# The last output projections and layer norm inside the last attention head, and one tile for both remainders of gate and up

### What does this kernel compute?

```python
def _layernorm(x, axis=-1, eps=1e-05):
    m = jnp.mean(x, axis=axis, keepdims=True)
    v = jnp.var(x, axis=axis, keepdims=True)
    return (x - m) / jnp.sqrt(v + eps)
...
    def _L0_attn_b_ref(x, Wq, bq, Wk, bk, Wv, bv, Wo, bo):
...
        q = (x @ Wq + bq).reshape(b, h, t, dh)
        k = (x @ Wk + bk).reshape(b, t, h, dh).transpose(0, 2, 3, 1)
        v = (x @ Wv + bv).reshape(b, t, h, dh).transpose(0, 2, 1, 3)
        logits = jnp.einsum('bhtd,bhds->bhts', q, k) * scale
        mask = jnp.triu(jnp.full((t, t), -jnp.inf, dtype=x.dtype), k=1)
        weights = jax.nn.softmax(logits + mask, axis=-1)
        out = jnp.einsum('bhts,bhsd->bhtd', weights, v)
        out = out.transpose(0, 2, 1, 3).reshape(b, t, h * dh)
        return out @ Wo + bo
...
        def _ghost_linear(x, idx, lut):
            w = lut[idx]
            return jnp.einsum('bsh,oh->bso', x, w)
        gate = _ghost_linear(x, gate_idx, lut)
        up = _ghost_linear(x, up_idx, lut)
        h = jax.nn.silu(gate) * up
        return _ghost_linear(h, down_idx, lut)
    x = L0_attn_a_x
    x = x + _L0_attn_a_ref(_layernorm(x, axis=-1), L0_attn_a_W_in, L0_attn_a_conv_w, L0_attn_a_conv_b, L0_attn_a_W_x, L0_attn_a_W_dt, L0_attn_a_b_dt, L0_attn_a_A_log, L0_attn_a_D, L0_attn_a_W_out)
    x = x + _L0_ffn_ref(_layernorm(x, axis=-1), L0_ffn_lut, L0_ffn_gate_idx, L0_ffn_up_idx, L0_ffn_down_idx)
    x = x + _L0_attn_b_ref(_layernorm(x, axis=-1), L0_attn_b_Wq, L0_attn_b_bq, L0_attn_b_Wk, L0_attn_b_bk, L0_attn_b_Wv, L0_attn_b_bv, L0_attn_b_Wo, L0_attn_b_bo)
    x = x + _L0_ffn_ref(_layernorm(x, axis=-1), L0_ffn_lut, L0_ffn_gate_idx, L0_ffn_up_idx, L0_ffn_down_idx)
    return x
```

### Which lines change?

Two things are changed. First, the output projection of the last pair of heads for token tiles 0 to 5 (units O 0 to 2) and the layer norm of tiles 0 to 3 (statistics, normalisation, and new units N of four transposes each) move into steps 4 to 7 of the last head; the normalisation of tiles 4 and 5 follows the last weighted sum; the transposes of these tiles, the fourth projection, and the layer norm of the last two tiles stand between the gate-up tiles of the first token half of the second feed-forward. For this the last head's transposed probabilities take a V buffer in every second pair of steps, the low gate-up weights are loaded four weighted sums earlier, and GpSimd splits the last W_o four steps earlier. Second, in both feed-forwards the remainder of gate (48 columns) and that of up (48) become one tile of 112 rows with six matmuls, the up rows starting at partition 64; it is the last tile of the first token half and the first of the second half. The weight arrays get 1392 columns in place of 1376.

```diff
+GATE_UP = 1392
...
+    UP_AT, FULL = P // 2, (FM - 1) * P
+    assert GATE_UP == 2 * FULL + UP_AT + FREM and FREM <= UP_AT
...
-        BW = INTER // 2
+        BW = GATE_UP // 4
...
+        late_units = {4: [("O", NP - 1, 0)], 5: [("O", NP - 1, 1)], 6: [("N", 0)], 7: [("O", NP - 1, 2), ("N", 1)]}
+        last_units = {0: ("N", 2), 1: ("O", NP - 1, 3), 4: ("N", 3)}
+
+        def turned_home(s):
+            return v2[0] if s % 2 and s >= NH * NT // 2 - 4 else pT[s % 2]
 
         def step_units(n):
             h, i = divmod(n, NT)
@@ -372,19 +380,20 @@
                     units.append(("O", r - 1, t))
                 if st >= NT and r + 1 < NP:
                     units.append(("V", r + 1, t))
+            if h == NH - 1:
+                units += late_units.get(i, [])
...
-        last_units = [("O", NP - 1, t) for t in range(NT // 2)]
         all_units = list(first_units)
         units_at = {}
         for n in range(NH * NT):
             units_at[n] = step_units(n)
             all_units += units_at[n]
-        all_units += last_units
+        all_units += last_units.values()
         unit_no = {u: k for k, u in enumerate(all_units)}
-        hi_no = {u: k for k, u in enumerate(u for u in all_units if u[0] in "KV")}
+        hi_no = {u: k for k, u in enumerate(u for u in all_units if u[0] in "KVN")}
...
         loop_jobs.append(NH * NT // 2 - 1)
+        loop_jobs += last_units.values()
...
                 if f == 1 and i == 1:
-                    e.wait_ge(pv_made, NH * NT // 2)
+                    e.wait_ge(pv_made, NH * NT // 2 - 4)
...
+        def f_tile(k):
+            n, m = divmod(k, FM)
+            return n, (m - n) % FM
+
+        def up_made(k, m):
+            if m == FM - 1:
+                return psum[UP_AT:UP_AT + FREM, f_slot(k)]
+            return psum[:, f_slot(k) + 1]
...
             Q = 2 * FM
-            n, m = divmod(k, FM)
+            n, m = f_tile(k)
             if sides[0] == 0:
                 if k == 0:
                     e.wait_ge(ld["wgu"], 32 * (f + 1))
                 if k >= 3:
                     e.wait_ge(f_mult, Q * f + k - 2)
-                if m == 0:
+                if k % FM == 0 and f == 0:
                     e.wait_ge(ln_lo, 4 * (2 * f + 1) + 2 * n + 2)
+                if k % FM == 0 and f == 1:
+                    e.wait_ge(unit_done, unit_no[("N", 2 * n + 1)] + 1)
             for g in sides:
-                mm = product(e, psum[0:MW[m], f_slot(k) + g], [
-                    (cut(wgu, slice(None), kt, slice(g * INTER + m * P, g * INTER + m * P + MW[m])),
+                at, rows = (g * FULL + m * P, P) if m < FM - 1 else (2 * FULL, UP_AT + FREM)
+                if g and m == FM - 1:
+                    continue
+                mm = product(e, psum[0:rows, f_slot(k) + g], [
+                    (cut(wgu, slice(None), kt, slice(at, at + rows)),
                      cut(xnT, slice(None), kt, slice(n * BANK, (n + 1) * BANK))) for kt in range(KD)])
             if sides[-1] == 1:
                 mm.then_inc(gu_made, 1)
...
+                    for m in (f_tile(n * FM + t)[1] for t in tiles)],
...
+                if f == 1 and k in last_units:
+                    pe_unit(e, last_units[k])
...
+        def pe_unit(e, u):
+            k = unit_no[u]
+            acc = psum[:, unit_bank(k)]
+            wait_unit_bank(e, k)
+            if u[0] == "N":
+                e.wait_ge(ln_xn, NT * 3 + 2 * u[1] + 2)
+                turn_tokens(e, acc, u[1]).then_inc(unit_made, 1)
+                return
...
+                if a == NP - 1:
+                    e.wait_ge(oT_lo, 8 * a + 4 + b + 1)
+                elif b == 0:
+                    e.wait_ge(oT_lo, 8 * (a + 1))
...
+                pT_pair = turned_home(s)
...
-            for t, u in enumerate(last_units):
-                unit(u)
-                if t >= 2:
-                    turn_normed(e, 3, t - 2)
-            turn_normed(e, 3, 2)
-            turn_normed(e, 3, 3)
...
+        def act_unit(e, u):
+            if u[0] == "N":
+                e.wait_ge(unit_made, unit_no[u] + 1)
+                src, dst = normed_views(psum[:, unit_bank(unit_no[u])], u[1])
+                nc.scalar.activation(dst[0], src, ACT.Copy).then_inc(unit_hi, 1)
+                return
...
-            act_layer_norm(e, 3)
             act_ffn(e, 1)
...
-        def dve_layer_norm(e, L, ready, residual=lambda i: None):
-
-            for g in range(NT // 2 + 2):
-                if g < NT // 2:
-                    residual(2 * g)
-                    residual(2 * g + 1)
-                    ln_statistics(e, L, g, ready)
-                if 1 <= g <= NT // 2:
-                    ln_normalise(e, L, g - 1)
-                if g >= 2:
-                    turned_low(e, L, g - 2)
+        def last_statistics(e, g):
+            ln_statistics(e, 3, g, lambda i: (unit_done, unit_no[("O", NP - 1, i // 2)] + 1))
...
+                if f == 1 and k in last_units:
+                    dve_unit(e, last_units[k])
+                if f == 1 and k == 1:
+                    last_statistics(e, 3)
+                if f == 1 and k == 2:
+                    ln_normalise(e, 3, 3)
...
+        def dve_unit(e, u):
+            k = unit_no[u]
+            acc = psum[:, unit_bank(k)]
+            if u[0] == "N":
+                e.wait_ge(unit_hi, hi_no[u] + 1)
+                src, dst = normed_views(acc, u[1])
+                nc.vector.tensor_tensor(dst[1], src, f32(dst[0]), ALU.subtract).then_inc(unit_done, 1)
+                return
...
+                if n == (NH - 1) * NT + 5:
+                    ln_normalise(e, 3, 0)
...
+                if p in (4, 5, 7):
+                    last_statistics(e, (4, 5, 7).index(p))
+                if p == 6:
+                    ln_normalise(e, 3, 1)
             value_lo(NH * NT - 1)
-            dve_layer_norm(e, 3, lambda i: (unit_done, unit_no[("O", NP - 1, i // 2)] + 1),
-                           lambda i: None if i % 2 else unit(("O", NP - 1, i // 2)))
+            ln_normalise(e, 3, 2)
...
-                if st in (12, 13):
+                if r + 1 < NP and st in (12, 13):
                     split("wo", r, st - 12)
+                if r + 1 == NP and st in (8, 9):
+                    split("wo", r, st - 8)
+                p = n - (NH - 1) * NT
+                if p in (4, 5, 7):
+                    pool_rstd(e, 3, (4, 5, 7).index(p))
+            pool_rstd(e, 3, 3)
...
+    full = INTERMEDIATE // P * P
+    between = np.zeros((gate.shape[0], P // 2 - INTERMEDIATE % P), gate.dtype)
+    both = np.concatenate([gate[:, :full], up[:, :full], gate[:, full:], between, up[:, full:]], axis=1)
     parts = []
-    for k in range(0, gate.shape[0], P):
-        for t in (gate, up):
-            parts += [t[k:k + P, c:c + half] for c in range(0, INTERMEDIATE, half)]
+    for k in range(0, both.shape[0], P):
+        parts += [both[k:k + P, c:c + half] for c in range(0, GATE_UP, half)]
```

More of the change, by code:

```diff
@@ L198, in decay_at @@
             return psum[:, 4 + j] if j < CT else decay[j % 3]
-        late = (top - 4 * (KD * 2 * INTER + FM * DM) * 2 - 64) // 32 * 32
+        late = (top - 4 * (KD * GATE_UP + FM * DM) * 2 - 64) // 32 * 32
         assert late >= shared
@@ L206, in hybrid_block @@
         fw = cursor(late)
-        wgu = fw.pair("wgu", [P, KD, 2 * INTER])
+        wgu = fw.pair("wgu", [P, KD, GATE_UP])
         wdn = fw.pair("wdn", [P, FM, DM])
@@ L241, in hybrid_block @@
             "p (c t) -> p c t", c=NH) for i in range(2)]
-        wgu_dram = [nc.dram_tensor(f"wgu_dram{i}", [P, KD, 2 * INTER], F32, kind="Internal").ap() for i in range(2)]
+        wgu_dram = [nc.dram_tensor(f"wgu_dram{i}", [P, KD, GATE_UP], F32, kind="Internal").ap() for i in range(2)]
         wdn_dram = [nc.dram_tensor(f"wdn_dram{i}", [P, FM, DM], F32, kind="Internal").ap() for i in range(2)]
@@ L330, in hybrid_block @@
         for kt in range(KD):
-            for g in range(2):
-                for c in range(0, INTER, BW):
-                    builds.append((wgu_dram, (slice(None), kt, slice(g * INTER + c, g * INTER + c + BW)), P, BW))
+            for c in range(0, GATE_UP, BW):
+                builds.append((wgu_dram, (slice(None), kt, slice(c, c + BW)), P, BW))
         for m in range(FM):
@@ L415, in unit_bank @@
                 return k % 6
-            if k < len(first_units):
-                return 4 + k % 4
-            return last_units.index(u)
+            return 4 + k % 4
         def wait_unit_bank(e, k):
@@ L620, in turn_normed, with turn_tokens @@
                 e.wait_ge(ln_lo, 4 * L + g - 1)
+            turn_tokens(e, psum[:, 6 + g % 2], g).then_inc(ln_turned, 1)
+        def turn_tokens(e, acc, g):
             for t in range(2):
                 for k in range(KD):
-                    mm = e.transpose(psum[:, 6 + g % 2, (2 * t + k) * P:(2 * t + k + 1) * P],
+                    mm = e.transpose(acc[:, (2 * t + k) * P:(2 * t + k + 1) * P],
```

(128 more changed lines are left out.)

### What does the profiler show before the change?

One profiled execution on the slowest core, in us unless ns is written; L12 is line 12 of the kernel. 1 busy time (PEld: TensorE's weight loads), 2 busy tenths in 40 slices (PEclk: granted clock), 3 DMA queues, 4 the chain that ended last, 5 costly groups with the idle time before them and its releaser, 6 DMA issues.

```text
span 879.1 us, 16344 instructions
## 1 busy us (share of the span) xinstructions
PE 815.6 (93%) x6056; PEld 706.3 (80%) x6056; DVE 643.3 (73%) x1115; ACT 522.1 (59%) x993; POOL 462.8 (53%) x516
## 2 busy tenths in 40 slices
PE   5999789889889999998999999999999999997898
PEld 4666678679777778877999999998999989996676
DVE  6989999999887566566766667766666766665644
ACT  6868999999864121045656566565655655554222
POOL 3521999989982513435565455555546555432100
PEclk9999899999999999999999999999999999999999
DMA  7663611211101201751101111101111001202100
GB/s 253 203 201 119 242 50 52 64 48 45 43 23 60 84 0 51 273 216 48 37 2 49 37 49 37 32 18 37 50 37 49 13 25 49 77 1 80 51 25 25
DMA packets 29742, 62.77 MB, mean 71 GB/s; under 512 B 2688, under 2 KB 15776, under 8 KB 29152
## 3 DMA queue, kind: packets, MB, share of 16 engines
q1 hardware_dynamic: 29664, 61.72, 21.2%
HBM read 47.92 MB, written 13.80 MB: 70 GB/s over the span
## 4 chain that ended last, share of the span: by engine, by line
PE 64%; DVE 11%; ACT 9%; POOL 8%; issue 6%; DMA 1%; SPq 0%; POOLq 0%; DVEq 0%; ACTq 0%
PE psum L313 19%; PE psum L314 18%; PE psum L315 18%; POOL weighted L1985 7%; PE psum L994 6%; ACT decay L1215 4%; ACT scaledT L1234 2%; DVE mask L1453 2%; DVE neg_max L1749 1%; PE psum L639 1%; PE psum L981 1%; DVE oT_lo L1769 1%; ACT probs L1337 1%; ACT oT_hi L1354 1%; DVE stats L1420 1%
## 5 line engine op out<-in xcount | busy, mean ns | idle before, releaser
L1882 POOL TENSOR_SCALAR probs<-probs,row_inv 128x128 f32<-128x128 f32 (+7 forms) x128 | 96.8, 756 | 182.3 <-DVE row_inv L1755 182.1
L1985 POOL TENSOR_TENSOR weighted<-states,rows 128x512 f32<-128x512 f32 x128 | 155.4, 1260 | 5.8 <-DVE states L1608 5.0
L1348 ACT ACTIVATE pT_hi<-psum 128x512 fp32r<-128x512 f32 (+1 forms) x192 | 87.3, 489 | 100.5 <-PE psum L994 100.4
L1337 ACT ACTIVATE probs<-psum,neg_max 128x128 f32<-128x128 f32 (+7 forms) x128 | 95.1, 743 | 24.0 <-DVE neg_max L1749 19.8
L1763 DVE TENSOR_TENSOR pT_lo<-psum,pT_hi 128x512 fp32r<-128x512 f32 (+1 forms) x192 | 100.5, 551 | 11.3 <-ACT pT_hi L1348 10.1
L1749 DVE TENSOR_REDUCE neg_max<-psum 128x1 f32<-128x128 f32 (+7 forms) x128 | 95.5, 747 | 7.7 <-PE psum L981 7.3
L732 PE MATMUL psum<-ident,scaledT 128*128 128x128 f32 x496 | 80.2, 286 | 17.1 <-DVE states L1608 10.8
L1215 ACT ACTIVATE decay<-dt,aneg 128x512 f32<-128x512 f32 x124 | 88.8, 716 | 5.3 <-DVE states L1608 5.3
L994 PE MATMUL psum<-ident,probs 128*128 128x128 f32 x576 | 85.5, 275 | 6.7 <-DVE pT_lo L1763 5.8
L313 PE MATMUL psum<-pT_hi,v_hi 128*128 128x256 f32 x320 | 89.8, 281 | 1.6 <-DVE pT_lo L1763 1.6
L315 PE MATMUL psum<-pT_hi,v_lo 128*128 128x256 f32 x320 | 90.0, 281 | 0.0
(11 more groups left out here) (199 smaller groups left out, 2244.7 us busy)
## 6 DMA issues: line engine op xcount, KB each, us to landing
rows<-bc_dram SPq DMA_DIRECT2D x33, 256.0 KB, 3.2
xn<-q_dram SPq DMA_DIRECT2D x16, 512.0 KB, 4.2
idx<-in_indices SPq DMA_DIRECT2D x8, 688.0 KB, 5.6
wq_raw<-in_Wq SPq DMA_DIRECT2D x8, 512.0 KB, 4.0
q_dram<-qstage SPq DMA_DIRECT2D x1, 4096.0 KB, 13.3
q_dram<-qstage SPq DMA_DIRECT2D x1, 3072.0 KB, 12.6
wgu_hi<-wgu_dram SPq DMA_DIRECT2D x2, 1376.0 KB, 6.5
wgu_lo<-wgu_dram SPq DMA_DIRECT2D x2, 1376.0 KB, 8.5
```

The costliest lines, as they stand in the source:

```text
L1337: nc.scalar.activation(dst, src, ACT.Exp, bias=neg_max[:, h, i:i + 1], accum_out=row_sum[:, h, i:i + 1]).then_inc(exp_done, 1)
L1985: nc.gpsimd.tensor_tensor(weighted[c], state(j), rows[s % 3][:], ALU.mult).then_inc(weighed, 1)
```

### What were the times without the change?

| | |
|---|---|
| median of 3 runs | 880.71 us (880.02 to 883.88) |
| profiled execution, its own time | 880.9 us |
| its span in the trace | 879.1 us |
| TensorE busy | 815.6 us (93%) |
| VectorE busy | 643.3 us (73%) |
| ScalarE busy | 522.1 us (59%) |
| GpSimd busy | 462.8 us (53%) |
| mean granted TensorE clock | 0.988 |

### What was expected?

The prediction took TensorE to be bound by a wait chain through VectorE between attention and the second feed-forward. Its terms, 9.3 + 2.8 + 1.3 - 0.8 = 12.6 us less, gave 868 us, range 863 to 873.

### Did it help?

The kernel now needs 1.1% less time.

| | before | after |
|---|---|---|
| median | 881.97 us (880.02 to 883.88, 4 runs) | 872.13 us (871.31 to 872.96, 4 runs) |
| ratio to the kernel before | | 0.9892, 95% interval 0.9873 to 0.991 |
| span of the profiled execution | 879.1 us | 869.5 us |

The medians are 9.8 us apart, the two spans 9.6. Cut at the same events, the traces show where the 9.6 us come from. Each number is the distance between the starts of two instructions (the last row: to the end of the span).

The account below looks back on a forecast made before the run.

Parts of the forecast that it names:

- the joint tile: Both feed-forwards: six matmuls fewer per token half win 2.8 us in the second and about 1.3 us in the first.
- The removed gap and the slow clock: Between last weighted sum and second feed-forward's first gate matmul: about 14.3 us removed, plus 1.2 us of slow clock.
- The moved work in the last head: Last head of attention: 36 matmuls and 8 transposes, 5.6 us, partly in idle places, make it 3.5 us longer.
- The other course that the forecast named: Last head: VectorE's order lengthens every step by 2 us, second feed-forward waits too; 16 us return, about 881; slower 0.02.
- The work between gate-up tiles: Second feed-forward: the fourth projection and two groups of transposes between gate-up tiles give back 2.7 us.
- VectorE's extra work in the first token half of the second feed-forward: There VectorE has 3.8 us more work than before, taken to cost 0.8 us.

### Why was the prediction right, but for the joint tile?

**The main cause: the chain between attention and the second feed-forward is gone.** Before, 14.24 us lay between the start of the last matmul of the last weighted sum and that of the first gate matmul; VectorE's residual sums, statistics, normalisations and low halves stood between them. After, they are 0.11 us apart. That is 14.13 us won; 4.5 us came back in other stretches, 3.48 of them in the last head, which leaves the measured 9.6. With the projections and the layer norm moved and the joint tile left out, the kernel took 871.75 us, as good as the whole change's 872.13; with the joint tile alone it took 879.97, 1.45 us below the kernel before and a ratio of 0.9987 (0.9973 to 1.0001) to the kernel before.

**The removed gap and the slow clock, 14.3 and 1.2 us: right.** Before, 14.24 us lay in the gap, and the first six gate matmuls took 2.58 us together, 0.43 each, with a mean granted clock of 0.66 from 820 to 825. After, the first six take 1.44 us, the first tile's twelve matmuls 0.24 us each from start to start, and no slow clock is in that stretch: 1.14 us less.

**The moved work in the last head, forecast at 3.5 us: right, at 3.48.** The forecast put 36 matmuls and 8 transposes in, 5.6 us of TensorE's time, and let idle places take a part of it. TensorE's timelines bear this out. From the seventh row maximum of the last head to the end of attention, TensorE waited for VectorE for 1.60 and 1.63 us before:

```profile
798.74 0.95 PE L994 MATMUL psum<-ident,probs 128*128 128x128 f32 x7 [1.60 <-DVE pT_lo L1763]
804.30 0.39 PE L313 MATMUL psum<-pT_hi,v_hi 128*128 128x256 f32 x1 [1.63 <-DVE pT_lo L1763]
```

After, it waited for 0.16, 0.28 and 0.43 us:

```profile
801.02 0.95 PE L1030 MATMUL psum<-ident,probs 128*128 128x128 f32 x7 [0.16 <-DVE pT_lo L1804]
806.09 0.36 PE L316 MATMUL psum<-wo_hi,oT_hi 128*128 128x256 f32 x1 [0.28 <-DVE oT_lo L1810]
808.62 0.36 PE L316 MATMUL psum<-v_hi 128*128 128x256 f32 x1 [0.43 <-DVE res L1773]
```

So 2.36 us of the moved work lie in former idle time, and the head is longer by the rest. The other course that the forecast named, with every step of the head held up by VectorE's new work, did not come: 0.87 us of waiting are all that is left there. Where they come from shows in the chain of waits of the kernel after (start, duration, what):

```profile
797.81 0.48 DVE oT_lo L1810
798.29 0.66 DVE stats L1457 x2
798.95 0.22 DVE mean_var L1460 x2
799.17 1.11 DVE neg_max L1790
800.28 0.61 DVE pT_lo L1804
800.88 0.14 issue
801.02 0.95 PE psum L1030 x7
...
807.10 0.68 DVE v_lo L1804
807.79 0.70 DVE res L1773
808.49 0.14 issue
808.62 0.36 PE psum L316
```

The statistics of the first tokens, 0.88 us of VectorE's time, stand ahead of the last row maximum and of a low half that the transposes at 801.02 wait for; the second projection's matmuls, 1.5 us of work from 799.19, do not wait for them, so that TensorE lost only 0.16 us there. The residual sum of the third projection (0.70 us) stands between the last low half and the last weighted sum, which takes over the third projection's PSUM bank: TensorE lost 0.43 us. The Trainium skill states in "PSUM — Partial Sum Buffer", section "Engine vs sequencer instructions", that VectorE's queue is strictly first in, first out. The trace agrees: the mask matmul that completes the scores of the last row maximum started at 798.54 and took 0.23 us, and the row maximum started only at 799.17, where the mean and variance ended. That TensorE's own work makes up the 3.48 us, and VectorE's order less than a microsecond, is read from these traces and was not tried in a kernel of its own.

**The work between gate-up tiles, forecast at 2.7 us: 2.14.** The projection takes 1.42 us, but a group of four transposes only 0.36 from its start to the next matmul. The forecast took the 0.66 us that the rows show as its duration, and durations of pipelined matmuls overlap.

**The joint tile, forecast at 2.8 us in the second and 1.3 in the first feed-forward: this step failed.** It held that TensorE, busy for 5.00 of 5.00 us, sets the pace, so that every matmul taken away is time won. In the second feed-forward the joint tile won 1.41 us beside the moved layer norm (56.57 without, 55.16 with it) and 1.52 us alone. In the first, it won nothing in the kernel after: 70.17 us, 69.99 without it and 69.89 before the change. Two other kernels with the same order of tiles (the joint tile alone, and the change with the last layer norm one place earlier) took 69.17 and 69.15 us there, 0.7 less than before the change, with less time at a low clock; one trace of each does not say which is the rule. VectorE does three operations of about 0.69 us per tile, 2.0 to 2.1 us together, for a joint tile as for a full one. A full tile costs TensorE 2.8 us and a joint one 1.4, so around the joint tiles the pace goes over to VectorE. In the kernel after, the second token half of the second feed-forward waits 1.59 us for VectorE's low half of the last transposes, and only 0.21 us when the joint tile is left out. In the first feed-forward the same can be read without any experiment. TensorE's timeline there, before:

```profile
288.64 0.47 PE L313 MATMUL psum<-xnT_hi,wgu_hi 128*128 128x512 f32 x1 [1.30 <-DVE xnT_lo L1446]
```

and after:

```profile
289.47 0.74 PE L316 MATMUL psum<-xnT_hi,wgu_hi 128*112 128x512 f32 x1 [2.71 <-DVE xnT_lo L1474]
```

The wait grew by 1.41 us, which is the six matmuls of 0.23 us that were dropped. With the joint tile at the end of both token halves nothing was won either: the second feed-forward took 56.60 us, as long as the 56.57 without any joint tile, and the down products waited 1.36 us for VectorE at its end. The Trainium skill, in "Perfetto Trace Analysis", section "Identifying the Most-Contended Engine", warns that TensorE's busy share is no good measure of its headroom. Here TensorE was busy for 54.87 of the 54.90 us of the second feed-forward before the change, and dropping 2.8 us of matmuls there gave 1.4 to 1.5.

**VectorE's extra work in the first token half of the second feed-forward, forecast at 0.8 us of loss: about 0.6 with full tiles.** With the projections and the layer norm moved and the joint tile left out, the second feed-forward took 1.62 us more than before (56.57 for 54.95). The added matmuls and transposes are 2.14 of it and the slow clock that went is 1.14 the other way, so that 0.62 us are left for VectorE's work and whatever else there is; TensorE's timeline marks 0.21 us of waiting. With the joint tile the wait is 1.59 us. With the last layer norm moved one place earlier, the second feed-forward took only 0.64 us less, since the first down product then waited 1.23 us for VectorE.

**The sum.** Forecast 12.6 us, measured 9.6 in the spans. The gap and the slow clock gave 15.3 us (forecast 15.5), the moved work took 5.6 back (forecast 6.2) and VectorE's extra work 0.6 (forecast 0.8). The joint tile gave 1.41 us in the second feed-forward, and the first took 0.28 us more: 1.1 us in place of 4.1, and these 3 us are what is missing. No term of the forecast holds the other 0.6 us of loss (0.77 ahead of the first feed-forward, less 0.21 in attention). So the 872.13 us lie near the upper end of the forecast 863 to 873, and it is the terms for the gap and the moved work that brought them there, not that for the joint tile. Of the 0.77 us that the kernel after was late already at the first feed-forward, the change is not shown to be the cause: the kernel with projections and layer norm moved but old weights, which runs the old code up to there, was late by 0.76 us too.

### What carries over to other kernels?

Before a matmul is counted as won, compare per tile what it costs TensorE with what the next engine does per tile: here 2.8 against 2.1 us became 1.4 against 2.1, and the saving turned into a wait. A serial chain between two stages that TensorE fills badly is worth its length, less the moved work that finds no idle place, once the work is spread into both neighbours: 14.1 us went and 5.6 came back (3.48 in the last head, 2.14 between gate-up tiles). Put a short tile where full tiles follow it, so that the engine behind can catch up: in the second feed-forward it won 1.41 us as the first tile of the second token half, and nothing as the last tile ahead of dependent work.

### What did the hardware show unexpectedly?

In the four profiled kernels with a joint tile the granted clock was low for 3.4 to 6.8 us within the first feed-forward, between 289 and 297 us; in the two without one (the kernel before, and the change without the joint tile) it stayed full there. Busy time of the kernel after around the joint tiles of the first feed-forward:

```profile
285.00:289.00 4.00, 1.76 (x8) 1.04 (x6) 2.92 (x5) 2.34 (x4) 3.92 (x3) 0.96 0.00 0
289.40:296.20 6.80, 6.73 (x17) 5.25 (x18) 4.72 (x6) 1.12 (x2) 6.63 (x5) 0.55 0.58 182
```

and of the change without the joint tile at the same place:

```profile
285.00:289.00 4.00, 3.09 (x14) 1.41 (x12) 2.96 (x5) 1.99 (x4) 3.92 (x3) 1.00 0.00 0
289.40:296.20 6.80, 5.83 (x25) 4.47 (x25) 4.80 (x7) 1.97 (x4) 6.63 (x5) 1.00 0.55 182
```

After a stretch in which TensorE was busy for 1.76 of 4 us, its granted clock fell from 0.96 to a mean of 0.55, next to the lower level (1.2 of 2.4 GHz), for 6.8 us; with 3.09 of 4 us busy it stayed full. So in these executions fewer matmuls there did not only turn into waiting; the matmuls that were left took longer. In the profiled execution of the joint tile alone the low clock lasted 3.4 us (mean 0.60), and the way from the first gate matmul to the first down product was 35.66 us, against 36.88 in the kernel after; which of the two is the usual one was not measured.

With the same busy time ahead, the clock fell in one trace and not in another. In attention TensorE was busy for 1.72 of 4 us from 400 to 404 both in the kernel before and in the change with the last layer norm one place earlier. Behind it, the clock of the kernel before fell to a mean of 0.59:

```profile
400.00:404.00 4.00, 1.72 (x17) 1.61 (x15) 3.56 (x7) 2.26 (x6) 1.82 (x3) 0.98 0.00 0
404.00:408.00 4.00, 4.00 (x24) 3.96 (x23) 1.60 (x5) 1.47 (x5) 2.77 (x3) 0.59 0.09 21
```

In the other it stayed full:

```profile
400.00:404.00 4.00, 1.72 (x17) 1.61 (x16) 3.52 (x8) 2.59 (x6) 1.81 (x3) 1.00 0.00 0
404.00:408.00 4.00, 3.47 (x31) 3.17 (x29) 3.00 (x8) 2.48 (x8) 2.10 (x3) 1.00 0.31 78
```

Three of the six traces have this low stretch (the kernel before, the whole change, and the change without the joint tile). The way from the first feed-forward to the seventh row maximum of the last head was 464.87 to 465.15 us in these and 463.34 to 463.56 in the other three. Differences of 1 to 2 us between totals can come from there, with the code in that place unchanged.
